# Two of eight experts of a capacity-routed layer computed for all tokens, inside the routing of the other six

## Chip, core and metric

The kernel runs on one core of one Trainium2 chip. The metric is the device time in microseconds of one execution; the median of three runs before the change is 975.44 us (973.46 to 976.89).

## What is computed

A stack of four latent-transformer layers works on x, 1024 tokens of 128 columns (16 sequences of 64), all in f32. Each layer is a cross attention, a self attention and a feed-forward layer of its own kind. The change is in the feed-forward layer of the second one, eight experts of which each token takes two, with a capacity:

```
probs = softmax(h @ router.T);  two largest per token, weights divided by their sum
capacity = ceil(1.25 * 1024 * 2 / 8) = 320 tokens per expert, the largest weights first
a token dropped by an expert: its weight 0; the kept weights divided by their sum
expert_out = (pre * silu(gate)) @ post        # pre, gate: 128 -> 512;  post: 512 -> 128
x = x + sum over the kept experts of weight * expert_out
```

The capacity decides only which weights are zero. So an expert's result may be computed for its 320 gathered tokens or for all 1024, if each token's result is multiplied by its weight, zero included.

## The kernel before

Each stage is written once for each engine (`pe_f1`, `act_f1`, `dve_f1`, and parts in the POOL and SP blocks); the engines run their own lists in order and meet at semaphores. TensorE's instructions run in the order written. Memory on chip is reused by hand: `work`, `big`, `et`, `e`, `k`, `q`, `at` are scratch, `slots` has four places for an expert's weights, and there are eight PSUM banks.

The second routed layer (stage 5) goes as follows.

Router: the normalized rows `xn` are transposed to `xnt` (L296), and eight small products give the logits (`pe_route`). SP loads experts 0 to 3 into the four places (L811) and sends `xn` twice to a table of rows in HBM (L817). VectorE makes softmax, the two choices and the gates.

Capacity (`dve_capacity`, `pe_capacity`): the 1024 weights of each expert are transposed (L2114), and VectorE finds the 320th largest bit by bit in eight steps: a count over 1024 columns (L2153), one product on TensorE that sums over the lanes of an expert (`same_expert`, semaphores `met` and `met_sum`), and small sums. Ties are cut by a prefix sum, and a second prefix sum gives each token its place (`pe_prefix`, L710, L712).

Lists (`dve_slots`, `pe_lists`): two halves of one-hot products (L878) turn the places into row numbers `row_id` for 8 x 320 = 2560 slots, 20 blocks of 128. `dve_slot_gates` makes the gate columns for `pe_slot_gates` (L889). While VectorE works, TensorE runs filler products of constants (`pe_idle_work`, L284).

Experts (`Routed`, `pe_routed`, `act_routed`, `dve_routed`, `pool_routed`, `sp_routed`): POOL gathers the rows of an expert (L848), TensorE transposes them (`turn`, L901), ScalarE copies the columns (L954). Then four chunks of 128 hidden columns: two products of 320 columns on TensorE, silu on ScalarE (L964), the product on VectorE (L1075). After chunk 1 of an expert TensorE makes the results of the expert before (`y`, 24 records of 128x128) and the next transposes. After chunk 2 VectorE scales those results by the gates (`rows_out`, L1060 and L1065), and POOL scatters them to a table `made` in HBM (L858), which is read back and added to x (L827, L1091). Chunk n waits until VectorE is done with chunk n - 2. A place in `slots` is loaded again once its expert's results are made.

The first feed-forward layer uses the same functions, with capacity 256 and no gate (`r0`, `gated` false).

## Time and profile before

| | before |
|---|---|
| median of the runs | 975.44 us |
| profiled execution | 973.93 us |
| its span | 972.1 us |
| TensorE busy in the span | 809.2 us (83%) |
| VectorE busy | 645.8 us (66%) |
| ScalarE busy | 332.3 us (34%) |
| POOL busy | 264.9 us (27%) |
| mean granted TensorE clock | 0.933 |
| stage of the change | about 309 to 451 us |

PE is TensorE, PEld its weight loads, DVE VectorE, ACT ScalarE, SP the engine that issues the plain DMAs. The letters `L312` name a line; many products go through one helper (`mm`, L312), so the tiles beside it say which they are.

### The profile page before, as it was taken

The numbers are of one execution on the slowest core, as the hardware profiler recorded it, in microseconds if no ns is written. First come the engines' busy times: TensorE is split into PE (matmuls) and PEld (weight loads), VectorE is DVE, ScalarE is ACT, GpSimd is POOL, SyncE is SP. The second block draws the span as 40 slices with busy tenths as digits, with TensorE's granted clock in tenths as the row PEclk, the third lists the DMA queues.
The fourth block names the chain that finished last, engine by engine and source line by source line (L and its number), as shares of the span: only waits on it lengthen the run. The fifth ranks groups of instructions, "written<-read, shape, count | busy, mean of one in ns | idle before, by whom it ended". The sixth has DMA issues, their size and how long they took to land.

```text
span 972.1 us, 18344 instructions
## 1 busy us (share of the span) xinstructions
PE 809.2 (83%) x6735; PEld 516.9 (53%) x6751; DVE 645.8 (66%) x1761; ACT 332.3 (34%) x872; POOL 264.9 (27%) x352
## 2 busy tenths in 40 slices
PE   5875977569787248996899899999997998988997
PEld 3533953245545115764466466666664665744764
DVE  3686137978887672334887877777776886876544
ACT  3100526937034002222274222222226853822021
POOL 2011735752630005521173000000004753710000
PEclk9997997979999559998989999999999998999999
DMA  9512420000001302301001011111102000000200
GB/s 364 216 50 90 139 71 1 2 2 1 2 1 76 98 0 74 136 23 52 1 2 35 25 33 40 39 34 40 37 11 66 3 4 1 3 1 1 66 9 22
DMA packets 26222, 45.47 MB, mean 47 GB/s; under 512 B 3617, under 2 KB 20897, under 8 KB 25121
## 3 DMA queue, kind: packets, MB, share of 16 engines
q1 hardware_dynamic: 23840, 39.72, 12.2%
q0 software_dynamic: 2304, 4.72, 1.6%
q8 instruction: 49, 0.80, 0.3%
q14 instruction: 29, 0.23, 0.1%
HBM read 34.99 MB, written 9.44 MB: 46 GB/s over the span
## 4 chain that ended last, share of the span: by engine, by line
PE 61%; DVE 18%; POOL 5%; issue 4%; ACT 4%; DVEq 3%; DMA 3%; SPq 1%; ACTq 0%; POOLq 0%
PE ps L312 54%; PE ps L1426 2%; POOL work L1265 2%; PE ps L1625 2%; DMA rsb<-in_rows 1%; DVE stats L256 1%; PE ps L284 1%; POOL big L1252 1%; PE ps L296 1%; POOL rstd L278 1%; DVE e L2153 1%; DVE work L1554 1%; DVE et L2006 1%; SPq L827 1%; DVE moments L259 1%
## 5 line engine op out<-in xcount | busy, mean ns | idle before, releaser
L312 PE MATMUL ps<-xnt,slots 128*128 128x512 f32 x424 | 200.0, 599 | 2.1 <-DVE et L2397 1.0
L312 PEld LDWEIGHTS ps<-slots,big 128*128 128x128 f32 (+1 forms) x1168 | 149.0, 190 | 57.3 <-issue 38.0
L312 PE MATMUL ps<-slots,big 128*128 128x128 f32 (+1 forms) x1168 | 153.6, 278 | 8.6 <-DVE big L2279 5.2
L278 POOL TENSOR_TENSOR rstd<-variance,minus_half 128x4 f32<-128x4 f32 x28 | 28.7, 1026 | 367.3 <-DVE variance L265 359.5
L312 PEld LDWEIGHTS ps<-xnt,slots 128*128 128x128 f32 x424 | 73.3, 192 | 63.0 <-issue 58.1
L284 PE MATMUL ps<-cbs 128*128 128x512 bf16 (+1 forms) x274 | 76.8, 406 | 29.0 <-DVEq L1093 12.2
L2088 ACT ACTIVATE work<-ps 128x512 f32<-128x512 f32 x72 | 42.9, 597 | 148.2 <-PE ps L312 148.2
L1119 DVE SCALAR_TENSOR_TENSOR x<-ps,gcol,x 128x128 f32<-128x128 f32 x288 | 81.0, 343 | 6.6
L2279 DVE TENSOR_TENSOR big<-work,ps 128x512 f32<-128x512 f32 x72 | 49.5, 687 | 47.4 <-ACT work L2088 47.0
L312 PE MATMUL ps<-big,work 64*128 64x128 f32 (+2 forms) x320 | 54.8, 436 | 15.0 <-DVE et L2006 4.5
L284 PEld LDWEIGHTS ps<-cbs 128*128 128x128 bf16 x290 | 29.9, 112 | 65.2 <-DVE variance L265 13.6
L312 PE MATMUL ps<-work,slots 128*128 128x320 f32 (+1 forms) x192 | 55.3, 429 | 2.8 <-ACT work L954 1.2
L848 POOL DMA_INDIRECT v<-rows,row_id x32 | 31.1, 971 | 78.0 <-DVE row_id L1016 68.8
L307 ACT COPY xnt<-ps 128x512 f32<-128x512 f32 x22 | 12.5, 586 | 105.8 <-PE ps L296 105.8
L2381 ACT ACTIVATE work<-ps 128x512 f32<-128x512 f32 x34 | 20.3, 597 | 79.2 <-PE ps L312 79.2
L858 POOL DMA_INDIRECT made<-e,row_id x36 | 35.2, 978 | 38.1 <-DVE e L1065 29.3
L312 PEld LDWEIGHTS ps<-work,slots 128*128 128x128 f32 x192 | 34.8, 194 | 17.3 <-issue 5.6
L312 PE MATMUL ps<-et,work 128*32 128x64 f32 x1536 | 37.2, 228 | 6.5 <-POOL work L1265 5.5
L1075 DVE TENSOR_TENSOR big<-work,ps 128x320 f32<-128x320 f32 x32 | 15.4, 485 | 38.7 <-ACT work L964 38.6
L312 PE MATMUL ps<-xnt,wsb 128*128 128x512 f32 x84 | 40.0, 615 | 1.3 <-ACT xnt L307 1.3
L312 PEld LDWEIGHTS ps<-big,work 64*128 64x128 f32 x320 | 24.6, 195 | 25.5 <-issue 12.8
L1672 ACT ACTIVATE e<-ps,low 128x64 f32<-128x64 f32 x128 | 29.8, 323 | 23.1 <-DVE low L1716 23.1
(351 smaller groups left out, 1465.1 us busy)
## 6 DMA issues: line engine op xcount, KB each, us to landing
slots<-in_l2f SPq DMA_DIRECT2D x36, 192.0 KB, 2.3
slots<-in_l1f SPq DMA_DIRECT2D x8, 768.0 KB, 5.1
slots<-in_l0f SPq DMA_DIRECT2D x8, 514.0 KB, 4.1
slots<-in_l3f SPq DMA_DIRECT2D x17, 192.0 KB, 2.4
made<-slots SPq DMA_DIRECT2D x2, 1024.0 KB, 16.1
rows<-xn SPq DMA_DIRECT2D x4, 512.0 KB, 6.4
et<-made SPq DMA_DIRECT2D x16, 128.0 KB, 2.6
cfs<-in_cf SPq DMA_DIRECT2D x1, 1801.0 KB, 9.2
```

The source lines that it names most:

```text
L278: pool.tensor_tensor(rstd[:, 4 * h:4 * h + 4], variance[:, 4 * h:4 * h + 4], minus_half[:, 4 * h:4 * h + 4], ALU.pow).then_inc(rstd_ready, 1)
L284: pe.matmul(bank(at)[:, 0:width], cstb("identb"), cstb("causal")[:, 0:width], start=True, stop=True)
L312: return pe.matmul(o, lhs, rhs, start=start, stop=stop)
L848: pool.indirect_dma_start(slot_rows(b), None, r.rows, bass.IndirectOffsetOnAxis(ap=row_id[:, b:b + 1], axis=0)).then_inc(rt_back[e % 4], 16)
L858: pool.indirect_dma_start(r.made, bass.IndirectOffsetOnAxis(ap=row_id[:, b:b + 1], axis=0), data, None).then_inc(rt_made[s], 16)
L1119: return dve.scalar_tensor_tensor(x[:, t, :], src, gate, x[:, t, :], ALU.mult, ALU.add)
L1265: pool.tensor_tensor(l1_values[:, s, :].rearrange("p (j h d) -> p j h d", j=4, d=HD), v[:, b, :].rearrange("p (h d) -> p h d", d=HD).unsqu ...
L1426: last = pe.transpose(bank(4 + i // 4)[:, i % 4 * 128:i % 4 * 128 + 128], exps[:, s, 128 * i:128 * i + 128], cst("ident"))
L1672: act.activation(exps[:, s, L * i:L * i + L], bank(SCORES[s])[:, L * i:L * i + L], ACT.Exp, bias=low[:, s, i:i + 1], scale=-1.0)
L2088: act.activation(silus[:, s % 2, :], bank(2 * (s % 2)), ACT.Silu).then_inc(f.silu, 1)
L2279: dve.tensor_tensor(h_at(s % 2, 0), silus[:, s % 2, :], bank(2 * (s % 2) + 1), ALU.mult).then_inc(f2.h, 1)
L2381: act.activation(silus[:, u % 2, :], bank(2 * (u % 2)), ACT.Silu).then_inc(f3.silu, 1)
```

## The change

Experts 6 and 7 leave the gathered loop (`DENSE = 2`, 6 experts, 15 blocks) and are computed for all tokens. Their 16 units (two experts, two halves of 512 tokens, four chunks of hidden columns) are two products of 512 columns each. Units 0 to 3 stand between the router and the weights' transposes, unit 4 after them, 5 to 11 after the small products of the search, 12 to 15 in place of the filler ahead of the first expert. ScalarE makes silu and copies the other factor to SBUF; POOL multiplies (`pool_dense`), for units 12 to 15 VectorE does, straight from PSUM. The results come in four groups of four tiles (four 128x128 products each) in bank 5, which ScalarE copies out: tiles 0 and 1 of group 0 after the search's last product, the rest between and behind the small products, two tiles of group 2 between the halves of the lists, group 3 after the slot gates in the loop. In experts 1 to 4 VectorE adds gate times dense result to x, one tile of 128 tokens after each chunk's product. The lists' products move from bank 5 to bank 4, the prefix sums from bank 6 to bank 4. The dense experts' weights are loaded first, into places 2 and 3, and experts 2 and 3 follow when their results are made. The weights of stages 3 to 11 are loaded by one DMA for nine, under one semaphore.

```diff
--- before.py
+++ after.py
@@ -722,15 +724,107 @@
+        dn_up = sem("dn_up")
+        dn_both = sem("dn_both")
+        dn_h = sem("dn_h")
+        dn_y = sem("dn_y")
+        dn_copied = sem("dn_copied")
+        def dense_silu(u):
+            return work[:, 512 * (u % 3):512 * (u % 3) + 512] if u % 3 < 2 else et[:, 0:512]
+        def dense_up(u):
+            return e[:, 512 * (u % 3):512 * (u % 3) + 512] if u % 3 < 2 else et[:, 512:1024]
+        def dense_hidden(g, c):
+            if g == 1:
+                return (q if c < 2 else at)[:, 512 * (c % 2):512 * (c % 2) + 512]
+            if g == 2:
+                a = 2048 * (c // 2) + 512 * (c % 2)
+                return big[:, a:a + 512]
+            return k[:, 512 * c:512 * c + 512]
+        def dense_y(d):
+            return xn[:, :, :].rearrange("p t d -> p (t d)") if d else work[:, 2944:3968]
+        def dense_bank(u):
+            return 2 if u % 2 else 6
+        def dense_unit(pe, u):
+            d, h, c = u // 8, u // 4 % 2, u % 4
+            if u % 8 == 0:
+                pe.wait_ge(rt_w[2 + d], 48)
+            if u >= 14:
+                pe.wait_ge(dn_h, u - 1)
+            elif u >= 2:
+                pe.wait_ge(dn_both, u - 1)
+            for part in range(2):
+                a = 512 * (1 - part) + 128 * c
+                last = mm(pe, bank(dense_bank(u) + part), slots[:, 2 + d, a:a + 128], xnt[:, 512 * h:512 * h + 512])
+            last.then_inc(dn_up, 1)
+        def dense_results(pe, g, first, n):
+            pe.wait_ge(dn_h, 4 * g + 4)
+            if g:
+                pe.wait_ge(dn_copied, g)
+            for i in range(first, first + n):
+                for c in range(4):
+                    a = 1024 + 128 * c
+                    last = mm(pe, bank(5)[:, 128 * i:128 * i + 128], dense_hidden(g, c)[:, 128 * i:128 * i + 128],
+                              slots[:, 2 + g // 2, a:a + 128], start=(c == 0), stop=(c == 3))
+            if first + n == 4:
+                last.then_inc(dn_y, 1)
+        def act_dense_unit(act, u):
+            act.wait_ge(dn_up, u + 1)
+            if u >= 3:
+                act.wait_ge(dn_h, u - 2)
+            last = act.activation(dense_silu(u), bank(dense_bank(u)), ACT.Silu)
+            if u < 12:
+                last = act.copy(dense_up(u), bank(dense_bank(u) + 1))
+            last.then_inc(dn_both, 1)
+        def act_dense_result(act, g):
+            act.wait_ge(dn_y, g + 1)
+            if g == 2:
+                act.wait_ge(rt_sent, 64)
+            a = 512 * (g % 2)
+            act.copy(dense_y(g // 2)[:, a:a + 512], bank(5)).then_inc(dn_copied, 1)
+        def pool_dense(pool):
+            for u in range(12):
+                pool.wait_ge(dn_both, u + 1)
+                pool.tensor_tensor(dense_hidden(u // 4, u % 4), dense_silu(u), dense_up(u), ALU.mult).then_inc(dn_h, 1)
+        def dve_dense_product(dve, u):
+            dve.wait_ge(dn_both, u + 1)
+            if u == 12:
+                dve.wait_ge(dn_h, 12)
+                dve.wait_ge(dn_y, 1)
+            dve.tensor_tensor(dense_hidden(u // 4, u % 4), dense_silu(u), bank(dense_bank(u) + 1), ALU.mult).then_inc(dn_h, 1)
         class Routed:
-            def __init__(self, n, src, capacity, slot, gated):
+            def __init__(self, n, src, capacity, slot, gated, experts):
                 self.n, self.src, self.capacity, self.slot, self.gated = n, src, capacity, slot, gated
+                self.experts = experts
                 self.slots = 8 * capacity
                 self.tiles = [min(128, capacity - a) for a in range(0, capacity, 128)]
                 self.pairs = capacity % 128 != 0
-                self.blocks = self.slots // 128
+                self.blocks = experts * capacity // 128
+                self.list_bank = 4 if gated else 5
                 self.rows = nc.dram_tensor(f"rows{n}", (2 * N + self.slots, D), F32).ap()
                 self.made = nc.dram_tensor(f"made{n}", (2 * N + self.slots, D), F32).ap()
@@ -810,17 +904,24 @@
             def load(e, s):
                 sp.dma_start(slots[:, s, 0:r.slot], r.src[e]).then_inc(rt_w[s], 16)
-            for s in range(4):
+            if r.gated:
+                for d in range(DENSE):
+                    load(r.experts + d, 2 + d)
+            for s in range(4 - DENSE if r.gated else 4):
                 load(s, s)
...
                 sp.dma_start(r.rows[N * j:N * j + N, :].rearrange("(t p) d -> p t d", p=128), xn[:, :, :]).then_inc(rt_sent, 16)
-            for e in range(4):
+            if r.gated:
+                for d in range(DENSE):
+                    sp.wait_ge(dn_y, 2 * d + 2)
+                    load(2 + d, 2 + d)
+            for e in range(r.experts - 4):
                 sp.wait_ge(rt_y, 8 * n + e + 1)
                 load(e + 4, e)
             for s in range(4):
-                sp.wait_ge(rt_made[s], stored(r, s, 2))
+                sp.wait_ge(rt_made[s], stored(r, s, 2 if s + 4 < r.experts else 1))
             for g in range(4):
                 for j in range(2):
                     a = T * j + 2 * g
...
-            pe_idle_work(pe, 8, at=0)
+            if not r.gated:
+                pe_idle_work(pe, 8, at=0)
             for h in range(2):
                 pe.wait_ge(rt_hot, 3 * r.n + h + 1)
                 for c in range(T * h, T * h + T):
-                    last = pe.matmul(bank(5)[:, 0:2 * r.blocks], lane_hot[:, c, :], block_hot[:, c, 0:2 * r.blocks],
+                    last = pe.matmul(bank(r.list_bank)[:, 0:2 * r.blocks], lane_hot[:, c, :], block_hot[:, c, 0:2 * r.blocks],
                                      start=(c == 0), stop=(c == 2 * T - 1))
                 if h == 0:
-                    pe_idle_work(pe, 4, at=0)
+                    if r.gated:
+                        dense_results(pe, 2, 2, 2)
+                    else:
+                        pe_idle_work(pe, 4, at=0)
             last.then_inc(rt_list, 1)
-            pe_idle_work(pe, 4, at=0)
+            if not r.gated:
+                pe_idle_work(pe, 4, at=0)
         def pe_slot_gates(pe, r):
             pe.wait_ge(rt_hot, 3 * r.n + 3)
             for c in range(2 * T):
-                last = pe.matmul(bank(5)[:, 0:3 * r.blocks], lane_hot[:, c, :], gate_hot[:, c, 0:3 * r.blocks],
+                last = pe.matmul(bank(r.list_bank)[:, 0:3 * r.blocks], lane_hot[:, c, :], gate_hot[:, c, 0:3 * r.blocks],
                                  start=(c == 0), stop=(c == 2 * T - 1))
             last.then_inc(rt_list, 1)
@@ -915,15 +1023,19 @@
                 last.then_inc(rt_y, 1)
             if r.gated:
-                pe_idle_work(pe, 14, at=0)
+                for u in range(12, 16):
+                    dense_unit(pe, u)
+                pe.wait_ge(dn_h, 15)
             turn(0)
-            for e in range(8):
+            for e in range(r.experts):
                 s = e % 4
-                pe.wait_ge(rt_w[s], 32 * n + 16 * (e // 4 + 1))
+                pe.wait_ge(rt_w[s], 32 * n + 16 * (e // 4 + 1 + (r.gated and 4 - DENSE <= e < 4)))
                 pe.wait_ge(rt_cols, 8 * n + e + 1)
...
                     if r.gated:
+                        if e == 0 and c == 1:
+                            pe.wait_ge(dn_h, 16)
                         waitfrom(pe, rt_h, 32 * n, 4 * e + c - 1)
                         for part in range(2):
                             a = 512 * (1 - part) + 128 * c
@@ -939,11 +1051,13 @@
                             if n == 0:
                                 pe.wait_ge(f0_b, 5)
                             pe_slot_gates(pe, r)
-                        if e < 7:
+                            if r.gated:
+                                dense_results(pe, 3, 0, 4)
+                        if e + 1 < r.experts:
                             turn(e + 1)
-            y(7)
-            pe.wait_ge(rt_rows, 8 * (n + 1))
+            y(r.experts - 1)
+            pe.wait_ge(rt_rows, 8 * n + r.experts)
             pe_keys(pe, n + 1, 3 * n + 3)
         def act_routed(act, r):
@@ -955,9 +1069,11 @@
                          bank(6 + e % 2)[:, 0:128 * len(blocks)]).then_inc(rt_cols, 1)
             columns(0)
-            for e in range(8):
+            for e in range(r.experts):
                 s = e % 4
                 for c in range(4):
+                    if r.gated and e == 0 and c == 0:
+                        act.wait_ge(dn_h, 16)
                     act.wait_ge(rt_up, 32 * n + 4 * e + c + 1)
                     if r.gated:
                         waitfrom(act, rt_h, 32 * n, 4 * e + c - 1)
@@ -968,7 +1084,9 @@
                             waitfrom(act, rt_y, 8 * n, e - 1)
                         act.activation(hidden(s, c, r), bank(c)[:, 0:r.capacity], ACT.Relu,
                                        bias=slots[:, s, 1024 + c:1025 + c]).then_inc(rt_h, 1)
-                    if c == 1 and e < 7:
+                    if c == 1 and e == 0 and r.gated:
+                        act_dense_result(act, 3)
+                    if c == 1 and e + 1 < r.experts:
                         columns(e + 1)
             act_keys(act, n + 1)
@@ -1032,13 +1150,18 @@
                 if i < 2:
                     dve.tensor_tensor(rest, rest, gate_part[:, i, :], ALU.subtract)
                     dve.drain()
+                    if r.gated:
+                        dve_dense_product(dve, 12 + i)
             last.then_inc(rt_hot, 1)
+            if r.gated:
+                dve_dense_product(dve, 14)
+                dve_dense_product(dve, 15)
         def dve_slot_gates_summed(dve, r):
             g = r.blocks
             dve.wait_ge(rt_list, 2 * r.n + 2)
-            parts = bank(5)[:, 0:3 * g]
+            parts = bank(r.list_bank)[:, 0:3 * g]
             dve.tensor_copy(slot_gate[:, 0:g], parts[:, 0:g])
             dve.drain()
             dve.tensor_tensor(slot_gate[:, 0:g], slot_gate[:, 0:g], parts[:, g:2 * g], ALU.add)
@@ -1074,12 +1197,17 @@
                             waitfrom(dve, rt_y, 8 * n, e - 1)
                         dve.tensor_tensor(hidden(e, c, r), silus[:, c % 2, 0:r.capacity],
                                           bank(2 * (c % 2) + 1)[:, 0:r.capacity], ALU.mult).then_inc(rt_h, 1)
+                        if 1 <= e <= 2 * DENSE:
+                            d, at = (e - 1) // 2, 4 * ((e - 1) % 2) + c
+                            dve.wait_ge(dn_copied, 2 * d + 2)
+                            dve.scalar_tensor_tensor(x[:, at, :], dense_y(d)[:, 128 * at:128 * at + 128],
+                                                     gates[:, at, r.experts + d:r.experts + d + 1], x[:, at, :], ALU.mult, ALU.add)
                         if c == 2 and e:
...
             if r.gated:
-                rows_out(7)
+                rows_out(r.experts - 1)
             dve_values(dve, n + 1)
             dve.drain()
             for j in range(2):
@@ -2109,19 +2237,30 @@
         edge_row = sem("edge_row")
         def pe_capacity(pe):
+            for u in range(4):
+                dense_unit(pe, u)
             pe.wait_ge(choice, 2)
...
             last.then_inc(weigh_turn, 1)
+            dense_unit(pe, 4)
             for i in range(len(SHIFTS)):
                 pe.wait_ge(met, i + 1)
                 mm(pe, bank(4)[:, 128:129], cstb("same_expert"), metb[:, 0:1]).then_inc(met_sum, 1)
+                if i < 7:
+                    dense_unit(pe, 5 + i)
+                else:
+                    dense_results(pe, 0, 0, 2)
             pe.wait_ge(edge, 1)
             mm(pe, bank(4)[:, 256:272], cst("ones"), edges[:, :]).then_inc(edge_row, 1)
+            dense_results(pe, 0, 2, 2)
             pe.wait_ge(choice, 3)
-            pe_prefix(pe, bank(6)[:, 0:64], picksb[:, 0:T, :].rearrange("p t e -> p (t e)"), T).then_inc(counted, 1)
+            pe_prefix(pe, bank(4)[:, 384:448], picksb[:, 0:T, :].rearrange("p t e -> p (t e)"), T).then_inc(counted, 1)
+            dense_results(pe, 1, 0, 1)
             pe.wait_ge(choice, 4)
-            pe_prefix(pe, bank(6)[:, 64:128], picksb[:, T:2 * T, :].rearrange("p t e -> p (t e)"), T).then_inc(counted, 1)
+            pe_prefix(pe, bank(4)[:, 448:512], picksb[:, T:2 * T, :].rearrange("p t e -> p (t e)"), T).then_inc(counted, 1)
+            dense_results(pe, 1, 1, 3)
+            dense_results(pe, 2, 0, 2)
         metb = sb("metb", [128, 1], BF16)
         edges = sb("edges", [128, 16])
@@ -2211,6 +2351,12 @@
         def act_f1(act, m):
             act_turn(act, m)
             act_probs(act, 1, 8)
+            for u in range(12):
+                act_dense_unit(act, u)
+            for g in range(3):
+                act_dense_result(act, g)
+            for u in range(12, 16):
+                act_dense_unit(act, u)
             act_routed(act, r1)
         def dve_f1(dve, norm):
@@ -2507,9 +2653,9 @@
             sp.dma_start(work[:, 0:B_COLUMNS], cb).then_inc(other_loaded, 16)
             sp.dma_start(cis[:, :], ci).then_inc(other_loaded, 16)
             sp.dma_start(rsb[:, :], rows.to_broadcast([128, ROW_COLUMNS])).then_inc(other_loaded, 16)
-            for i in range(1, STAGES):
+            for i in range(1, 4):
                 a = WEIGHT_AT[WEIGHTS[i][0][0]][0]
-                n = sum(width for _, width in WEIGHTS[i])
+                n = sum(width for _, width in WEIGHTS[i]) if i < 3 else WEIGHT_COLUMNS - a
                 sp.dma_start(wsb[:, a:a + n], weights[:, a:a + n]).then_inc(w_loaded[i], 16)
             sp_clear(sp)
             sp.wait_ge(cleared, 64)
@@ -2545,6 +2691,7 @@
                 if st == 3:
                     pool_l1x(pool)
                 if st == 5:
+                    pool_dense(pool)
                     pool_routed(pool, r1)
                 if st in (7, 10):
                     pool_self(pool, st)
```

Not shown: declarations, banks passed by name (`list_bank`), the same bounds (`r.experts` for 8) in the other loops.

## Rows read from the trace of the kernel before

**Rows 1.** Stretches: busy us (x instructions) of each engine, granted clock, DMA share, GB/s.

```profile
169.50:190.00 20.50, 11.97 (x232) 5.12 (x220) 19.33 (x28) 20.50 (x103) 15.78 (x21) 1.00 0.01 2
...
316.20:357.20 41.00, 10.34 (x53) 6.67 (x53) 28.44 (x134) 1.70 (x3) 0.00 (x0) 0.50 0.18 55
318.40:369.70 51.30, 15.67 (x83) 7.70 (x84) 35.51 (x156) 0.89 (x3) 5.04 (x6) 0.59 0.12 36
...
373.80:436.00 62.20, 60.55 (x327) 44.68 (x327) 20.34 (x52) 15.66 (x36) 27.76 (x29) 1.00 0.25 83
```

**Rows 2.** Chain that ended last, router to first gathered rows: start us, us, what.

```profile
315.74 2.67 PE ps L312 x16
...
326.23 1.98 PE ps L2114 x8
328.34 1.28 DVE e L2153
...
330.79 1.28 DVE e L2153
...
349.68 0.62 PE ps L312 x2
...
351.57 0.23 PE ps L710
...
360.91 0.46 PE ps L878 x8
...
368.47 0.56 PE ps L901 x3
```

**Rows 3.** The same chain in the loop over the experts.

```profile
372.07 0.45 PE ps L889 x16
...
373.84 2.42 PE ps L312 x8
...
382.00 2.16 PE ps L312 x8
...
397.96 2.16 PE ps L312 x8
```

**Rows 4.** Timeline of TensorE's weight loads, kernel start and after the stage.

```profile
7.87 0.34 PEld L312 LDWEIGHTS ps<-ctxc,wsb 128*128 128x128 f32 x1
...
12.14 0.34 PEld L312 LDWEIGHTS ps<-ctxc,wsb 128*128 128x128 f32 x1 [0.52 <-issue]
12.73 0.19 PEld L312 LDWEIGHTS ps<-ctxc,wsb 128*128 128x128 f32 x1 [0.26 <-issue]
...
437.59 0.19 PEld L312 LDWEIGHTS ps<-ctxc,wsb 128*128 128x128 f32 x1 [0.24 <-issue]
...
440.16 0.19 PEld L312 LDWEIGHTS ps<-wsb,ctxc 128*128 128x128 f32 x1 [0.24 <-issue]
```

**Rows 5.** Costliest groups (page, section 5): busy us, mean ns, idle before.

```profile
L2088 ACT ACTIVATE work<-ps 128x512 f32<-128x512 f32 x72 | 42.9, 597 | 148.2 <-PE ps L312 148.2
L1119 DVE SCALAR_TENSOR_TENSOR x<-ps,gcol,x 128x128 f32<-128x128 f32 x288 | 81.0, 343 | 6.6
L2279 DVE TENSOR_TENSOR big<-work,ps 128x512 f32<-128x512 f32 x72 | 49.5, 687 | 47.4 <-ACT work L2088 47.0
...
L307 ACT COPY xnt<-ps 128x512 f32<-128x512 f32 x22 | 12.5, 586 | 105.8 <-PE ps L296 105.8
```

**Rows 6.** Timeline, VectorE and POOL side by side, two earlier stages.

```profile
176.46 1.16 DVE L1344 TENSOR_REDUCE small<-ps 128x16 f32<-128x1024 f32 x1
...
177.00 1.07 POOL L1265 TENSOR_TENSOR work<-v,work 128x512 f32<-128x512 f32 x1
...
219.09 2.98 DVE L1964 TENSOR_TENSOR q<-xnt,cfs 128x512 f32<-128x512 f32 x2
```

**Rows 7.** Timeline of the loop: an expert's results, and a wait.

```profile
378.55 2.96 PE L312 MATMUL ps<-slots,big 128*128 128x128 f32 x24
...
385.29 0.84 PEld L312 LDWEIGHTS ps<-work,slots 128*128 128x128 f32 x4 [0.27 <-DVE big L1075]
```

More of the change, by code:

```diff
@@ L906, in y @@
                 pe.wait_ge(rt_h, 32 * n + 4 * (e + 1))
+                if e == 1 and r.gated:
+                    pe.wait_ge(dn_copied, 2 * DENSE)
                 if e == 1:
@@ L957, in act_routed @@
             columns(0)
-            for e in range(8):
+            for e in range(r.experts):
                 s = e % 4
                 for c in range(4):
+                    if r.gated and e == 0 and c == 0:
+                        act.wait_ge(dn_h, 16)
                     act.wait_ge(rt_up, 32 * n + 4 * e + c + 1)
@@ L1009, in dve_slots @@
             dve.wait_ge(rt_list, 2 * r.n + 1)
-            dve.tensor_copy(spare, bank(5)[:, r.blocks:2 * r.blocks])
+            dve.tensor_copy(spare, bank(r.list_bank)[:, r.blocks:2 * r.blocks])
             dve.drain()
-            dve.scalar_tensor_tensor(row, bank(5)[:, 0:r.blocks], 128.0, spare, ALU.mult, ALU.add)
+            dve.scalar_tensor_tensor(row, bank(r.list_bank)[:, 0:r.blocks], 128.0, spare, ALU.mult, ALU.add)
             dve.drain()
@@ L1067, in rows_out @@
                 last.then_inc(rt_rows, 1)
-            for e in range(8):
+            for e in range(r.experts):
                 if r.gated:
```

19 lines of the change are left out of this document (11 added, 8 removed).

## Prediction

> **What bounds the kernel now.** I read first the busy table of the stage of the second routed layer, stretch by stretch [rows 1]. It has two halves that are unlike each other. From the router's product to the first gathered rows (318.4 to 369.7) TensorE is busy 15.67 us of 51.3, and a good part of that is filler; VectorE is busy 35.51 us. From 373.8 to 436.0 TensorE is busy 60.55 of 62.2 us, at the full clock of 2.4 GHz: the experts are bound by TensorE. Then I read the chain of waits for the first half [rows 2]: VectorE runs the capacity search, one step each 330.79 - 328.34 = 2.45 us, and TensorE gives one small product per step, of some 0.2 us as the one at 351.57 (0.23 at half clock). The chain for the second half [rows 3] holds TensorE almost alone, and two experts take 397.96 - 382.00 = 15.96 us. The granted clock in 316.2 to 357.2 is 0.50, that is 1.2 GHz, since TensorE had so little to do [rows 1]. So the change moves work from a stretch where TensorE is the bound to one where it idles. The question is how much of the new work stands in front of the small products for which VectorE waits, since TensorE takes its instructions in order.
>
> **Prices.** A 128x512 product of this kind is two records; at half clock they follow each other at (12.14 - 7.87)/5 = 0.854 us, at full clock at (440.16 - 437.59)/6 = 0.43 us [rows 4]. A dense unit is two products: 3.42 us at half, 1.72 us at full clock. A tile of dense results is four 128x128 products; 24 records of such products took 2.96 us [rows 7], so 8 records take 0.99 us (1.97 us at half). ScalarE's silu and copy of a unit are 0.60 + 0.59 = 1.18 us, VectorE's product 0.69 us, a gated add 81.0/288 = 0.28 us [rows 5]; POOL's product is 1.07 us [rows 6].
>
> **Experts 6 and 7 out of the loop.** The loop is bound by TensorE and goes in equal pairs: -15.96 us [rows 3]. What follows the last expert (scatter, sums) is the same, since expert 5 has the tiles of expert 7.
>
> **Four units between router and weights' transposes.** They start at 315.74 + 2.67 = 318.4 [rows 2], when the clock is at half [rows 1]. At the kernel's start TensorE began its stream at about 7.8 with weight loads 0.85 us apart, and the step to the shorter spacing came between 12.14 and 12.73 [rows 4]: about 4.7 us after the start. I take the same here, full clock from 323.1. Unit 0 ends at 321.8; unit 1 does 1.3 us at half clock and the other 62% at full, to 324.2; units 2 and 3 end at 325.9 and 327.6. ScalarE keeps up at 1.18 us a unit. The transposes were free to start at 326.23, so they start 1.4 us late, but take half of their 1.98 us: **+0.45 us**. Bounds: -0.9 (the four units are over in time) and, at half clock throughout, 318.4 + 13.7 = 332.1, then 1.98: +5.9.
>
> **Eight units' places in the search.** Unit 4 runs beside VectorE's first count, and units 5 to 11 and two result tiles follow the eight small products. A unit and a small product take 1.72 + 0.2 = 1.92 of 2.45 us: **0**, with 0.5 us spare a step; VectorE's path is the cover. Without it (half clock) a step takes 3.62 us, +1.17. ScalarE and POOL take 1.18 and 1.07 us of each step, on other buffers. In the last step two tiles (1.97) fit as well.
>
> **Result tiles between edges and lists.** The edge product ended at 350.30 and may end 0.3 earlier at full clock; then two tiles, 1.97 us, stand before the first prefix sum, which starts at 352.0 where VectorE had it at 351.57 and could use it 0.3 earlier. From there to the second half of the lists TensorE has 1 + 3 + 2 + 2 = 8 tiles (7.9 us), two waits until ScalarE has copied bank 5 (0.6 each, the first partly beside the prefix: 1.0 together) and three small groups (two prefixes, the first half of the lists), 0.3 each at full clock after the 0.46 of such a group at 360.91: 9.9 us in all, to about 362.0. VectorE had the second half of the lists ready at 360.91 [rows 2] and would have it there again, as its chain loses and wins some 0.3 us on the way. 15 blocks for 20 make each one-hot and list operation a little shorter. Together **+1.0 us** on the row numbers, beside the +0.45 of the start; the gathers and the first transposes come 1.45 us later. Bounds: 0 and, with every tile at half clock, about +12.
>
> **Units 12 to 15** take the filler's place: 4 x 1.72 = 6.9 us in the 7.1 us between lists (361.4) and gathered rows (368.47) [rows 2]. Unit 14 waits for VectorE's product 12, unit 15 for product 13, and both are put into the gate columns, which cost VectorE 2 x 0.69 us and have the time. Products 14 and 15 end at about the time that the first expert needs their banks. **0**; bounds 0 and +1.7, one unit late. On ScalarE the copies of result groups 0 to 2 and the silus of units 12 to 15 stand ahead of the copy of the first gathered columns, for which TensorE waits: the last silu follows unit 15 by 0.6 us, before the transposes are done. ScalarE no longer loads the silu table in the first expert; nothing waited for it.
>
> **Last result group.** Four tiles, 3.95 us, come after the slot gates and before the second transposes. TensorE was idle there: from 372.07 + 0.45 + 0.4 for the transposes to 373.84, 0.9 to 1.1 us [rows 3]. **+2.9 us**; that is no longer inside the routing at all.
>
> **Sixteen gated adds** in experts 1 to 4. TensorE's weight loads already wait for the product behind VectorE's row scaling, 0.27 us [rows 7]. One add per expert stands ahead of that product: 4 x 0.3 = **+1.2 us**; the other twelve lie in VectorE's idle time (20.34 busy of 62.2 [rows 1]). Bounds: 0 and 16 x 0.28 = +4.5.
>
> **Loads.** The first two loads of the stage are now the dense experts', and those of experts 4 and 5 still follow the results of 0 and 1: **0**; experts 2 and 3 are loaded after the dense results, and one expert's time, 8 us, lies between the last of them and its use. POOL's queue: the twelve products all end before the row numbers, when the gathers start. SP: nine weight loads at the start become one, same bytes, and nothing waits for them before the fourth stage: **0**.
>
> **Sum:** -15.96 + 0.45 + 1.0 + 2.9 + 1.2 = -10.4 us. The profiled execution took 973.93 us (span 972.1), so it would take 963.5; the median of the runs, 975.44, is 1.5 above it, and I forecast 975.44 - 10.4 = 965.0.
>
> **Where a rule of the skill speaks against it.** In 169.5 to 190.0 TensorE was busy 11.97 of 20.5 us, 58%, in short bursts, at a granted clock of 1.00 [rows 1]; the search would have 78%. The Trainium skill, "TensorE: Matmul & The Clock Gate", section "A second HAM failure mode: psum-queue depth-cycling", says that frequent short idles between groups can make the clock go back and forth between its levels. The row speaks against it here, so the sum keeps full clock; the rival below has the other. Second, two VectorE products of 128x512 that read two SBUF tensors took 2.98 us beside a POOL operation, 1.49 each, where 0.69 is usual with an operand in PSUM [rows 5, 6]; a reduction from PSUM beside POOL's product took 1.16 us and POOL 1.07 [rows 6]. The Trainium skill, "GPSIMD Engine Reference", section "Key points", says that POOL contends with VectorE instructions that have two SBUF inputs. The search's count reads PSUM; only its two one-column additions are exposed, some 0.3 us a step. If POOL doubled half of them, +1.2, with the small routing operations +2: 967.
>
> **Rivals.**
> 1. *Clock goes back and forth* (0.12). Half of the 17 us of search at half clock is 2.4 steps at +1.17, 2.8 us; as much lateness again in the result tiles, 1.5: 969.5. For: the 0.5 us idle in each step. Against: the 58% row.
> 2. *Small products come late* (0.12): a unit waits for ScalarE or POOL and is still running when VectorE's product is due. 0.5 us in each of eight steps, +4: 969. For: three engines in a ring of two bank pairs; against: each has 0.5 us or more spare.
> 3. *More is hidden* (0.06): clock not at half at 318.4 (-1.3) and adds free (-1.2): 962.5.
> 4. *Half clock to the end of the routing, slower* (0.06). First units +5.9, search 7 x 1.17 = 8.2, last step +1.8, tiles before the prefix +2.7, the eight tiles after it 15.8 us for 7.9 with copies, +9.5: 28.1 in place of 1.45, so 965.0 + 26.7 = 991.7. It decides from about two fifths of that, 10.4 us. For: rows 1 have 0.50 for 41 us; against: TensorE was busy 10.34 of those 41 us, and would now be busy nearly all the time.
> 5. *It doesn't take two experts out of the time* (0.04): were the loop bound by gathers or loads, nothing is won and 5.5 is paid, 981. TensorE's 60.55 of 62.2 us speaks against.
>
> **Numbers.** Forecast 0.60, its own range 962 to 968. A measurement of this kernel can tell about 0.3%, 2.9 us, from no change. Rivals 1 to 3 are faster too; some of 2 may reach no change. Faster 0.87, same 0.05, slower 0.08. The range 960.5 to 971.5 takes in the forecast, the first three rivals and the runs' own spread.
>
> **What would show it.** Counts still 2.45 us apart and granted clock 1.00 from about 323; transposes of the weights at 327.6; row numbers 1 to 2 us later than now; three TensorE tiles more after the slot gates; six experts at 8.3 us for experts 1 to 4. Counts 3.6 us apart or a clock of 0.5 in the search would make it wrong, as would a gap before expert 0 of more than 2 us.

## The result, and the profile after

The changed kernel takes 966.06 us (median of four runs, 964.3 to 967.21), the kernel before 975.51 in the same comparison; the ratio is 0.9903 with a 95% interval of 0.988 to 0.9926. That is 9.4 us less. In three later comparisons the changed kernel stood at 0.9915, 0.989 and 0.9882. The profiled execution took 964.3 us, span 962.5.

The stage (from x after the self attention to x after this layer) took 141.72 us before and takes 131.68 us: 10.0 us less. That is the quantity to compare: in all the profiles of this study the stage began between 308.7 and 312.3 us, for code that is the same up to there but for the weight loads, and what follows it took 520.1 to 525.1 us. So the 1.15 us by which the stage begins later in this profile than in that of before are not of the change.

The stretches of the changed kernel (length, then busy us and number of instructions of PE, PEld, DVE, ACT and POOL, granted clock, DMA share, GB/s) answer to [rows 1]:

```profile
319.60:323.90 4.30, 4.30 (x6) 1.75 (x6) 3.14 (x31) 2.12 (x4) 0.00 (x0) 0.50 1.05 320
323.90:372.30 48.40, 41.85 (x207) 23.65 (x205) 36.85 (x130) 15.85 (x30) 19.60 (x17) 1.00 0.08 23
331.70:348.90 17.20, 14.54 (x37) 5.13 (x36) 13.74 (x50) 7.51 (x14) 7.70 (x7) 1.00 0.00 0
380.00:428.20 48.20, 45.13 (x244) 32.97 (x242) 19.72 (x56) 12.19 (x28) 16.27 (x17) 1.00 0.22 74
```

From 323.9 to the first expert TensorE is at full clock, busy 41.85 of 48.4 us where it was 15.67 of 51.3 (from the router's product on, mostly at half clock). The loop is nearly as full as before: 45.13 of 48.2 us from the third chunk on, 94%, where it was 97%.

The chain of waits of the changed kernel (start us, us, what), against [rows 2, 3]:

```profile
316.90 2.79 PE ps L314 x16
...
324.65 1.20 DVEq L693
...
326.73 1.28 DVE gates L707
...
328.59 1.13 DVE picks L2282
...
330.54 1.11 PE ps L2244 x8
...
331.77 1.28 DVE e L2292
...
334.22 1.28 DVE e L2292
...
350.52 0.19 PE ps L314
...
365.05 0.19 PE ps L980 x8
365.25 7.15 PE ps L314 x16
372.42 0.60 ACT work L790
...
373.53 2.39 PE ps L314 x8
375.93 0.40 PE ps L995 x16
376.32 3.66 PE ps L314 x32
...
380.20 2.16 PE ps L314 x8
...
388.09 2.16 PE ps L314 x8
...
404.59 2.16 PE ps L314 x8
...
424.10 3.08 PE ps L314 x24
```

The search has its old step, 334.22 - 331.77 = 2.45 us. The four units of dense work ran as forecast: the products began at 319.52 and ended at 328.90. But the transposes (330.54) did not wait for them. The chain before them is VectorE's, with three pieces that it hadn't had: 1.20 us waiting for the second of two operations that together took 1.43, then 1.28 and 1.13 us. The timeline shows what ran beside them:

```profile
324.43 1.43 DVE L690 TENSOR_TENSOR picks<-cfs,best_atf 128x64 f32<-128x64 f32 x2
...
324.47 1.30 POOL L807 TENSOR_TENSOR k<-work,e 128x512 f32<-128x512 f32 x1 [9.11 <-ACT e L792]
...
326.66 1.27 POOL L807 TENSOR_TENSOR k<-work,e 128x512 f32<-128x512 f32 x1 [0.88 <-ACT e L792]
326.73 1.28 DVE L707 TENSOR_TENSOR gates<-gates,tmp 128x64 f32<-128x64 f32 x1
...
328.38 1.26 POOL L807 TENSOR_TENSOR k<-et 128x512 f32<-128x512 f32 x1 [0.45 <-ACT et L792]
328.59 1.13 DVE L2282 SCALAR_TENSOR_TENSOR picks<-picks,gates 128x64 f32<-128x64 f32 x1
```

These VectorE operations have 64 columns and two SBUF inputs, and take 0.36 (the first row, which is two of them) and 0.23 us by themselves. Each ends within 0.1 us of the end of the POOL product beside it (325.77, 327.93, 329.64).

Which operations are caught differs from profile to profile. Six profiles have this same POOL program (those of the experiments below are counted in). All six have the first row, at 1.43 us. Two of them also have the other two; in the other four it is the copies behind them, which have one SBUF input. The profile of the changed kernel run beside the experiment with products tied to the counts is one of these:

```profile
328.43 1.27 POOL L807 TENSOR_TENSOR k<-work,e 128x512 f32<-128x512 f32 x1 [1.08 <-ACT e L792]
...
328.61 1.24 DVE L2279 COPY picks<-picks 128x64 f32<-128x64 f32 x2
...
330.35 1.60 DVE L2284 COPY xi<-picks 128x1024 f32<-128x1024 f32 x1
```

They take 0.30 and 0.69 us otherwise. The sum is nearly the same: the transposes come 10.71 to 10.87 us after the router's product in all six.

Step by step, by the start of the same instruction in both profiles:

| | before | after | change | forecast |
|---|---|---|---|---|
| router's product to transposes | 7.83 | 10.87 | +3.04 | |
| transposes to first count | 2.11 | 1.23 | -0.88 | |
| both | | | +2.16 | +0.45 |
| first count to edges | 21.06 | 21.00 | -0.06 | 0 |
| edges to row numbers | 12.76 | 13.26 | +0.50 | +1.0 |
| row numbers to first chunk | 7.52 | 7.50 | -0.02 | 0 |
| first to third chunk | 4.16 | 6.51 | +2.35 | +2.9 |
| third chunk to the last expert's scaled results | 63.21 | 48.21 | -15.00 | -14.8 |

The last row ends with the last expert's scaled results, that is with the first TensorE product that waits for them. It is two experts (-15.96) and the adds (+0.96, forecast +1.2). The rest (start of the stage to the router's product +0.12, end -0.09) is as it was.

### The profile page after: what moved, and what is told of

It reads as the page before. It is cut to its first block, busy times and chain, and to the rows that moved or that the text cites. A ratio compares the mean times of both kernels' runs of the same rounds, so it can differ in the third digit from the quotient of the medians.

```text
span 962.5 us, 18526 instructions
## 1 busy us (share of the span) xinstructions
PE 830.3 (86%) x6813; PEld 525.8 (55%) x6828; DVE 650.0 (68%) x1767; ACT 345.8 (36%) x894; POOL 271.1 (28%) x354
## 4 chain that ended last, share of the span: by engine, by line
PE 62%; DVE 18%; POOL 5%; ACT 4%; issue 4%; DVEq 3%; DMA 3%; SPq 1%; ACTq 0%; POOLq 0%
PE ps L314 56%; PE ps L1554 2%; POOL work L1393 2%; PE ps L1753 2%; DMA rsb<-in_rows 1%; DVE stats L258 1%; PE ps L298 1%; POOL rstd L280 1%; POOL big L1380 1%; DVE e L2292 1%; DVE work L1682 1%; DVE et L2134 1%; DVE moments L261 1%; SPq L928 1%; PE ps L286 1%
## 5 line engine op out<-in xcount | busy, mean ns | idle before, releaser
L314 PE MATMUL ps<-xnt,slots 128*128 128x512 f32 x488 | 233.2, 607 | 2.1 <-DVE et L2543 1.0
L314 PEld LDWEIGHTS ps<-slots,big 128*128 128x128 f32 (+1 forms) x1152 | 145.4, 189 | 55.4 <-issue 39.1
L314 PE MATMUL ps<-slots,big 128*128 128x128 f32 (+1 forms) x1152 | 150.0, 276 | 8.3 <-DVE big L2425 4.1
L314 PEld LDWEIGHTS ps<-xnt,slots 128*128 128x128 f32 x488 | 86.2, 195 | 76.3 <-issue 69.9
L286 PE MATMUL ps<-cbs 128*128 128x512 bf16 (+1 forms) x245 | 65.9, 390 | 28.9 <-DVEq L1221 12.2
L286 PEld LDWEIGHTS ps<-cbs 128*128 128x128 bf16 x260 | 26.3, 110 | 59.8 <-DVE variance L267 13.8
L314 PE MATMUL ps<-work,slots 128*128 128x320 f32 (+1 forms) x160 | 46.8, 432 | 2.2 <-ACT work L1068 1.3
L959 POOL DMA_INDIRECT made<-e,row_id x31 | 30.4, 980 | 37.7 <-DVE e L1188 28.8
L314 PEld LDWEIGHTS ps<-work,slots 128*128 128x128 f32 x160 | 29.7, 199 | 14.1 <-issue 4.8
L314 PEld LDWEIGHTS ps<-et,work 128*32 128x32 f32 x1536 | 25.5, 112 | 21.6 <-POOL work L1393 10.8
```

The source lines that it names most:

```text
L286: pe.matmul(bank(at)[:, 0:width], cstb("identb"), cstb("causal")[:, 0:width], start=True, stop=True)
L314: return pe.matmul(o, lhs, rhs, start=start, stop=stop)
L959: pool.indirect_dma_start(r.made, bass.IndirectOffsetOnAxis(ap=row_id[:, b:b + 1], axis=0), data, None).then_inc(rt_made[s], 16)
```

## The experiments

Two theories stood for the 3 us before the transposes. A: POOL's product keeps VectorE's operations with two SBUF inputs from finishing. B: the units on TensorE or ScalarE's stores slow VectorE. All kernels are the changed one with the edit shown, unless said.

**POOL's products late.**

```diff
         def pool_dense(pool):
 
+            pool.wait_ge(choice, 2)
             for u in range(12):
```

> POOL's first product waits until VectorE has the weights for the transposes ready (choice reaches 2); all else as in the changed kernel. Theory A (POOL's product holds back the VectorE operations with two SBUF inputs): the three routing operations of 1.43, 1.28 and 1.13 us go back to 0.2 to 0.4 us, the weights are ready some 7.8 us after the router's product instead of 10.9, and since the four dense units end 9.4 us after it, the transposes start at 9.4: 1.4 to 1.5 us earlier than in the changed kernel, and the row numbers and the end too (about 964.5 where the changed kernel has 966). Theory B (TensorE's units or ScalarE's stores slow VectorE): the three operations stay above 1 us, nothing moves.

The single time was 969.34 us, slower than the changed kernel, where 964.5 was expected; the stage took 135.42 us. The transposes came 9.26 us after the router's product, not 10.87, and the three operations took their usual 0.36, 0.23 and 0.23 us, though the units ran on TensorE and ScalarE beside them. So far A. The first count came 10.43 us after the router's product, 0.49 us later than in the kernel before (9.94): that is the forecast's +0.45. But from the first count to the eighth it took 22.10 us instead of 17.11. Its timeline:

```profile
336.17 1.26 POOL L808 TENSOR_TENSOR q<-et 128x512 f32<-128x512 f32 x1 [0.80 <-ACT et L792]
336.35 1.10 DVE L2302 CUSTOM_DVE_ANT_0 found<-found,step_i 128x2 uint16<-128x2 uint16 x1
...
339.06 1.26 POOL L808 TENSOR_TENSOR at<-work,e 128x512 f32<-128x512 f32 x1 [1.63 <-ACT e L792]
339.11 1.23 DVE L2298 CUSTOM_DVE_ANT_0 trial<-found,cis 128x2 uint16<-128x2 uint16 x1
...
342.44 1.26 POOL L808 TENSOR_TENSOR at<-work,e 128x512 f32<-128x512 f32 x1 [2.12 <-ACT e L792]
...
342.96 0.76 DVE L2302 CUSTOM_DVE_ANT_0 found<-found,step_i 128x2 uint16<-128x2 uint16 x1
```

The search's own additions of one column (`found`, `trial`), 0.15 us otherwise, now fell beside POOL's product, and again ended with it. Not every operation on SBUF is held: the operation before the first addition (`metb`) has one SBUF column as its input, and takes its usual 0.22 us beside the product that holds the addition.

```profile
332.45 1.26 POOL L808 TENSOR_TENSOR k<-work,e 128x512 f32<-128x512 f32 x1
...
332.70 0.22 DVE L2296 TENSOR_SCALAR metb<-count,cfs 128x1 bf16<-128x1 f32 x1
332.83 0.90 DVE L2298 CUSTOM_DVE_ANT_0 trial<-found,cis 128x2 uint16<-128x2 uint16 x1
```

In the changed kernel each product happens to start within 0.1 us of a count (346.38 POOL, 346.44 count; the first one 0.3 us after its count), and is over before the additions come. POOL's work cost nothing there because of when it ran. The forecast's "0" had not seen that: it asked only how long POOL's work was.

**POOL's first four turns with a second product.**

```diff
                 pool.wait_ge(dn_both, u + 1)
+                if u < 4:
+                    pool.tensor_tensor(work[:, 1024 + 480 * u:1504 + 480 * u], dense_silu(u)[:, 0:480], dense_up(u)[:, 0:480], ALU.mult)
```

> POOL makes a second product of 480 columns into scratch in each of its first four turns, so that it is busy nearly throughout the routing. Theory A: more of VectorE's two-input operations fall beside POOL; the weights for the transposes are ready at least 2 us later than in the changed kernel (over 12.9 us after the router's product), while the eight counts, which read PSUM, stay 2.44 us apart with 1.28 us each. Theory B: no more than 0.3 us of change.

One time, 973.73 us. The transposes came 15.59 us after the router's product, 4.7 us later than in the changed kernel; first to eighth count took 17.42 us, 0.3 more than in the changed kernel, and the stage 137.73 us. Its VectorE operations beside a POOL that is always busy:

```profile
328.20 0.99 DVE L694 TENSOR_TENSOR share<-best,tot 128x16 f32<-128x16 f32 x1
...
329.27 1.14 DVE L700 TENSOR_TENSOR gates<-picks,share 128x64 f32<-128x64 f32 x1
...
330.33 1.30 DVE L704 TENSOR_TENSOR tmp<-picks,share 128x64 f32<-128x64 f32 x1
...
331.70 1.08 DVE L707 TENSOR_TENSOR gates<-gates,tmp 128x64 f32<-128x64 f32 x1
...
332.85 2.27 DVE L2281 COPY picks<-picks 128x64 f32<-128x64 f32 x2
...
335.05 1.33 DVE L2282 TENSOR_TENSOR picks<-picks 128x64 f32<-128x64 f32 x1
```

These rows are seven operations (the copies are two) that take 0.15 to 0.23 us alone. Each took about one POOL product, the copies of one SBUF input too (2.27 us for two that take 0.30 together). A reciprocal of 128x8 between them (327.94, one SBUF input) kept its 0.19 us. B is out by both experiments: ScalarE and TensorE did the same work, and each edit was to POOL alone.

**Products late and the adds moved**, with the changed kernel beside it.

```diff
-                        if 1 <= e <= 2 * DENSE:
-                            d, at = (e - 1) // 2, 4 * ((e - 1) % 2) + c
+                        for t in ([0], [1, 2], [], [3])[c] if 1 <= e <= 2 * DENSE else ():
+                            d, at = (e - 1) // 2, 4 * ((e - 1) % 2) + t
```

> POOL's products late as in the first experiment, and the gated add of chunk 2 moved up behind that of chunk 1, where VectorE waits for silu. Theory A, and that the adds cost by standing in front of the product of chunk 3: 1.4 to 1.5 us and 0.9 us off, 2.4 us in all; about 0.9975 of the changed kernel, and 0.988 of the kernel before. Rival (the adds lengthen the loop by contention of their own, wherever they stand): only the 1.5 us.

> The changed kernel once more, on the same chip as the others, as their base: 0.990 of the kernel before (0.988 to 0.993).

Against the kernel before, this was 0.9906 (0.9875 to 0.9936) and the changed kernel 0.9915 (0.99 to 0.993): no difference that holds. In the profiles the stage took 130.76 and 131.71 us. Six runs of this version lay between 959.67 and 969.92 us, those of the changed kernel between 965.58 and 966.68. In the profiled run only three additions were caught (1.13, 1.24 and 0.40 us), and the search took 18.88 us; in the profile of the first experiment it had been 22.10. So where the products fall against the additions is not fixed by this version, and costs up to 5 us. That this makes the whole spread is likely, but not shown: a version below that fixes it spreads by 6.8 us.

**The kernel before with fillers** (products that nobody reads) in the places of the dense units: ahead of the weights' transposes, behind them, and behind each small product of the search.

```diff
+            pe_idle_work(pe, 32)
...
+            pe_idle_work(pe, 8)
...
+                pe_idle_work(pe, 8)
```

> The kernel before, with filler products of constants in the places of the dense units: 32 of 512 columns between router and transposes, 8 after the transposes and after each small product of the search. Nothing is moved out of the experts' loop and POOL has no product. If TensorE's clock stays at its upper level through the search (the forecast's ground), counts stay 2.45 us apart, the granted clock is 1.00 from about 5 us after the router's product, the transposes start 9.2 to 9.5 us after it and take half as long; the whole kernel is 0 to 1 us slower or faster, no more. If the clock goes back and forth in the short gaps (rival 1), stretches of 0.50 show in the search and steps of 3.6 us. If faster clock alone were what the change lives on, this kernel would be several us faster too.

976.28 us, ratio 1.0006 (0.9997 to 1.0016). The stretches of its search:

```profile
330.00:340.00 10.00, 8.39 (x45) 3.58 (x44) 7.45 (x25) 0.00 (x0) 0.00 (x0) 1.00 0.00 0
340.00:350.00 10.00, 7.93 (x39) 3.00 (x40) 7.85 (x28) 0.00 (x0) 0.00 (x0) 1.00 0.01 2
```

With TensorE busy 79 to 84% in bursts the clock stayed at its upper level, the first count started 10.23 us after the router's product (9.94 in the kernel before), and the counts were 17.10 us from first to eighth. Stage: 141.74 us, where the kernel before has 141.72. So the short idles don't bring the clock down in this search; the passage of the Trainium skill that the forecast had named ("TensorE: Matmul & The Clock Gate", section "A second HAM failure mode: psum-queue depth-cycling") describes a clock that goes back and forth, and no row here shows that. The higher clock wins nothing here: the transposes start 1.23 us later behind the fillers (9.06 us after the router's product, not 7.83), and the first count follows them 0.94 us sooner. What the change wins is the two experts.

**Without the last result group and the adds.** This leaves the dense experts' contribution out of the output: the group, its copy and the sixteen adds are taken out.

```diff
-                            if r.gated:
-                                dense_results(pe, 3, 0, 4)
...
-                        act_dense_result(act, 3)
...
-                        if 1 <= e <= 2 * DENSE:
-                            d, at = (e - 1) // 2, 4 * ((e - 1) % 2) + c
-                            dve.wait_ge(dn_copied, 2 * d + 2)
...
```

Not shown: two waits that counted on the group, changed to fit.

> Leaves out the last group of dense results (products, copy) and all sixteen gated adds, so that the dense experts are missing from the output; the rest of the dense work is done. Forecast's terms: the third chunk of the first expert starts 2.4 us earlier after its first (4.2 us instead of 6.5), and the rest of the loop takes 1.0 us less (43.1 instead of 44.06 us). Rival: TensorE would wait there for the gates and products of VectorE anyway, so that under 1 us of the 2.4 comes back.

First to third chunk 4.11 us instead of 6.51, -2.40; third chunk to the last scaled results 47.24 instead of 48.21, -0.97. (The 44.06 us of the expectation end where the last expert's results begin, 4.15 us earlier.) Both terms are what they seemed, and the rival (under 1 us of the 2.4) is out. The 47.24 us are also 15.97 less than the 63.21 of the kernel before: two experts by themselves, as forecast. In the chain, VectorE's gate sums now follow the slot gates directly, where four tiles stood in the changed kernel (376.32, above):

```profile
374.84 2.39 PE ps L314 x8
377.24 0.41 PE ps L995 x16
...
377.67 0.17 DVE slot_gate L1161
```

**Only the adds moved**, the second edit above alone.

> Only the adds are moved (two behind chunk 1, none behind chunk 2). The loop from the third chunk of the first expert to the last results takes 43.1 instead of 44.06 us if the adds cost by their place ahead of the product of chunk 3, 44.0 if they cost wherever they stand.

Third chunk to the last scaled results 47.15 us, -1.06 with all sixteen adds done: they cost by their place. Time 964.80 (one run), stage 131.12 us: the part up to the third chunk was 0.56 us longer than the changed kernel's (70.71 and 70.15), so the stage shows half of the gain. Those 0.56 us lie before the end of the router's product, in code that is the same: from the stage's start to there it took 10.37 us here and 9.78 in the changed kernel's first profile. In all the profiles this part took 9.60 to 10.37 us, so a difference of half a us between stages is read from the router's product on.

**Products tied to the counts.**

```diff
+            pool.wait_ge(choice, 2)
             for u in range(12):
+                if u == 2:
+                    pool.wait_ge(weigh_turn, 1)
+                if 3 <= u < 11:
+                    pool.wait_ge(dn_go, u - 2)
                 pool.wait_ge(dn_both, u + 1)
...
-                last
+                last.then_inc(dn_go, 1)
```

> POOL's products are tied to VectorE's counts: products 0 and 1 start when the weights for the transposes are ready, 2 when they are transposed, 3 to 10 each when a step of the search has set its next trial, 11 follows 10. Theory A': in the first experiment the search took 22.1 us instead of 17.1 because POOL's products of 1.26 us fell on VectorE's additions of one column with two SBUF inputs (0.90, 1.10, 1.23 us for 0.15); beside the count, which reads PSUM, they cost nothing. Then the transposes start 9.1 to 9.4 us after the router's product, the search (first to eighth count) takes 17.1 us, no small addition is over 0.2 us, the stage is 1.2 to 1.5 us shorter than the changed kernel's 131.7 us, and the runs spread by under 3 us. Rival (the search became longer because all of POOL's work moved into it): the search stays above 20 us.

> The same with the gated add of chunk 2 moved behind that of chunk 1. Stage 2.2 to 2.5 us shorter than the changed kernel's 131.7 us, so about 129.3; whole time about 963.5, 0.9975 of the changed kernel run beside it, and 0.988 of the kernel before. Rival as in the experiment before: no faster than the changed kernel.

> The changed kernel again, as base on the same chip: 0.990 to 0.992 of the kernel before, stage 131.7 us, search 17.1 us, transposes 10.7 to 10.9 us after the router's product.

Ratios to the kernel before: 0.989, 0.9877 with the moved add, and 0.989 for the changed kernel; none is clear of the others, and the expected 0.9975 of the changed kernel did not show. The runs spread by 3.1 us, and by 6.8 with the moved add, not by under 3. The profiles say more. The transposes come 8.91 us after the router's product, the search takes 17.23 us, no addition is over 0.16 us. But from the eighth count to the edges it is 4.96 instead of 3.89 us, since I had let the twelfth product follow the eleventh:

```profile
349.65 1.26 POOL L814 TENSOR_TENSOR big<-et 128x512 f32<-128x512 f32 x1
...
349.66 1.28 DVE L2313 TENSOR_SCALAR edges<-cfs,found 128x8 f32<-128x8 f32 x1
```

The operation that writes the edges takes 0.23 us otherwise. Stage 130.82 us, 129.99 with the moved add, 132.13 for the changed kernel beside them; from the router's product on 120.89, 120.30 and 121.76. That is 0.9 and 1.5 us less, where 1.2 to 1.5 and 2.2 to 2.5 were expected, and the 1.07 us at the edges is more than what is missing. The rival, a search above 20 us, is out.

**The twelfth product later**, in the gated kernel with the moved add.

```diff
+                if u == 11:
+                    pool.wait_ge(choice, 3)
                 pool.wait_ge(dn_both, u + 1)
```

> As the gated kernel with the moved add, but POOL's twelfth product waits for the ties (choice reaches 3), when VectorE itself waits for the prefix sum. In the gated kernels it fell on the small operation that writes the edges, 1.28 us instead of 0.23, and took back 1.07 us. Theory: from the eighth count to the edges 3.9 us again instead of 4.96, the product costs 0.4 us or less where it now stands, and the stage takes 129.0 to 129.4 us where the changed kernel takes 131.7 and the gated one with the moved add 130.0. Rival: every place between search and lists costs the same 1 us, stage 130.0.

> The changed kernel as base on the same chip: 0.989 to 0.992 of the kernel before; the version beside it should be 2.3 to 2.7 us faster.

961.52 us (959.82 to 963.91) against 964.78 (963.03 to 965.15) of the changed kernel beside it, 0.9861 and 0.9882 of the kernel before (intervals 0.9838 to 0.9883 and 0.986 to 0.9904). Eighth count to edges 3.91 us, as expected, and the rival is out: stage 129.18 us, the shortest that computes everything, 2.7 us under the 131.93 of the changed kernel beside it (and 2.65 from the router's product on). The medians differ by 3.3 us. The intervals overlap, so the gain of this version over the changed kernel is shown by the stage in the profiles rather than by the ratio. Its product beside VectorE's wait for the prefix sum:

```profile
351.57 0.20 DVE L2326 CAST picksb<-picks 128x64 bf16<-128x64 f32 x1
351.84 1.27 POOL L816 TENSOR_TENSOR big<-et 128x512 f32<-128x512 f32 x1 [2.25 <-DVE picksb L2326]
...
352.65 0.22 DVE L2328 TENSOR_TENSOR picks<-ps,edger 128x64 f32<-128x64 f32 x1 [0.88 <-PE ps L714]
```

The product ends at 353.11, but the operation of 352.65 takes its usual 0.22 us: it reads one input from PSUM. The next one, with two SBUF inputs, starts at 352.95 and takes 0.24.

## Why the prediction was right, point by point

The forecast was 965.0 us, the median is 966.06; forecast change -10.4, measured -9.4, in the stage -10.0.

*Bound and gain.* The loop was bound by TensorE and gave back two experts whole (15.97 us without adds and last group), and the chain after it is unchanged.

*Four units in front.* Their own timing was right: full clock from 323.9 after a start at 319.5, 4.4 us against the 4.7 taken from the kernel's start, and an end 9.2 us after the router's product, as forecast. The term built on it, +0.45, was mis-sized: measured +2.16. The step that failed is "the transposes were free to start at 326.23": VectorE was 3 us late with the weights, because three of its operations each waited for a POOL product. With POOL's products out of the way the same term measured +0.49. The forecast had this mechanism beside the rule of the Trainium skill, left it out of the sum, and priced it at +2 in all from the pair of "1.49 us" products [rows 6], a slowing to half speed. It is not that, and those rows did not say so: 1.49 is the mean of 0.68 and 2.38 us. The second of the two began while a POOL product was under way, and ended 0.54 us after it (222.07, POOL 221.53):

```profile
219.30 2.23 POOL L1785 TENSOR_TENSOR xi<-xi,xi_rstd 128x1024 f32<-128x1024 f32 x1
219.69 2.38 DVE L1964 TENSOR_TENSOR q<-xnt,cfs 128x512 f32<-128x512 f32 x1
```

What the runs show is an operation that doesn't get through until POOL's instruction is done: a small one costs what is left of POOL's 1.27 us, whatever its own size, and a reader of PSUM nothing. The Trainium skill, "GPSIMD Engine Reference", section "Key points", names contention with VectorE instructions that have two SBUF inputs or are in a 2-port mode; the first kind is what stalled here. The copies and the edges operation with one SBUF input that stalled as well would be the second; one SBUF input alone doesn't do it (the 0.22 us column and the 0.19 us reciprocal beside POOL's products), but the mode in which an operation ran stands in no trace.

*Search.* 0 was right for the changed kernel, but in part by luck. TensorE had 0.44 us to spare in a step, as said. That POOL's products cost nothing hung on their start with the count, and a different start costs up to 5 us. Their price was too low as well: 1.27 us, not the 1.07 of [rows 6].

*Result tiles.* +1.0 became +0.50. The waits were as worked out; two tiles after the edges cost 0.2 us less than I had it and the halves of the lists less, with 15 blocks.

*Units 12 to 15.* 0, as forecast, but with nothing to spare. The chain that ends last no longer runs through the gathers there: it runs through the units' records (365.25, 7.15 us for the forecast's 6.9) and the last silu (372.42), which ended at 373.02, after the transposes of the first expert (372.79) and not before them. *Last group.* +2.9 became +2.35, as its sixteen 128x128 products took 3.66 us in the chain, not 3.95, and filled 1.3 us of idle time, not 1.0. *Adds.* +1.2 became +0.96.

*Rivals.* The clock did not go back and forth, and was at half for 4.3 us only (1 and 4); the small products were not late in the search, whose step kept its 2.45 us (2). The costs beside the two experts were forecast as +5.55 and are 15.96 - 10.04 = 5.92 us: one term was 1.7 us too small, three together were 1.3 us too large. The sum is better than its parts: that it came within 1.1 us is luck to that extent.

## What to carry to other kernels

Work moved under another engine's chain is free only if three things hold: the engine has the time, its instructions don't stand ahead of what the chain waits for, and its instructions don't hold the chain's own small operations. For POOL the last one is a matter of where its instruction starts: beside VectorE operations that read PSUM or beside an idle VectorE it cost nothing, beside small operations with two SBUF inputs, and some with one, each product cost up to its own length. A semaphore from the chain fixes the start (in the three kernels that have it eight of POOL's products start 0.02 to 0.04 us before a count), where "as soon as its inputs are there" leaves it to chance. And before a mean of a group is taken as a price, the instructions in it are worth looking at one by one.

## What was not expected of the hardware

- A VectorE operation of 0.15 to 0.23 us with two SBUF inputs, started during a POOL product of 1.27 us, took up to 1.33 us and ended with it within 0.1 us. Some with one SBUF input were held as well: one of 0.23 us took 1.28, two copies of 0.30 us together 2.27, a copy of 128x1024 1.60 instead of 0.69. A column (0.22 us), a reciprocal of 128x8 (0.19) and counts that read PSUM (1.28) were not.
- POOL's product was hardly longer for it, 1.26 to 1.32 us, but for two that began while VectorE's copy of 128x1024 was under way: 1.53 in the changed kernel's first profile (330.09, copy 329.79 to 330.48), and 1.52 in that of its last repetition.
- POOL's product of two full 128x512 tiles takes 1.27 us, where the products with a broadcast operand in [rows 6] took 1.07.
